# Thought stage of a two-layer decoder: mean from row sums, up layer on the centred state, halves of 256 columns, scales stored as rows

## The edit

- Mean: ScalarE's copy of the down layer's result also sums each row; the row sums, spread to the two sequences (`picked`), give the state's mean in one small product, to which the mean of the constant part is added (`fixed_mean`, `base_mean`).
- The up layer runs on the centred state times gamma. The inverse root is applied to its turned result on VectorE, with a bias (`bias`) that holds beta's share, which goes along as a further row of `tT`, and `d1_b`; Gelu then writes `hT`.
- Up layer, turns, Gelu and down layer are in two halves of 256 columns, with banks and semaphores of their own.
- Ternary weights: clipped by VectorE while they are kept from PSUM, all of them (ScalarE kept half of them before); their turns stand at two places of a step.
- Scales: turned to rows, copied, stored in DRAM and loaded back broadcast to all partitions, in place of products of ones with diagonal matrices.
- The start: turns of x2 first, the last token's column copied out of them; gate, columns1 and rows1 are loaded in the block before; gate products at other places.

The diff, cut to its core (most removed lines stand in the functions above):

```diff
-            for n in range(GROUPS):
-                sp.dma_start(early["d1b"][n * PAD:(n + 1) * PAD, :], dram["d1b"][n:n + 1, :].to_broadcast([PAD, D]))\
-                    .then_inc(early_in["d1b"], 16)
+            sp.dma_start(early["d1b"][:], dram["d1b"]).then_inc(early_in["d1b"], 16)
             sp.dma_start(d1[:], dram["d1"]).then_inc(d1_in, 16)
+            sp.dma_start(W["gate"][:], dram["gate"]).then_inc(second_in, 16)
+            sp.dma_start(W["columns1"][:], dram["columns1"]).then_inc(second_in, 16)
+            sp.dma_start(W["rows1"][:], dram["rows1"].to_broadcast([128, 4 * D])).then_inc(second_in, 16)
             sp.dma_start(d2[:], dram["d2"]).then_inc(d2_in, 16)
...
+        ternary = []
+        for l in range(1, K_STEPS + 2):
+            if l > 1:
+                ternary += [(l, "before", 2, l - 2, 0, tw), (l, "before", 2, l - 2, 1, up0)]
+            if l <= K_STEPS:
+                ternary += [(l, "behind", 1, l - 1, 0, up1 if l == 1 else tw), (l, "behind", 1, l - 1, 1, turn1)]
+        def groups(l, place):
+            return [(n, g) for n, g in enumerate(ternary) if g[0] == l and g[1] == place]
...
+            def rows(k):
                 if k >= 2:
...
+                    sp.wait_ge(low, 2 * (k - 2) + 1)
                 sp.dma_start(w1_rows[k % 2][:], dram["w1"][k]).then_inc(w1_in[k % 2], 16)
+                if k >= 2:
+                    sp.wait_ge(low, 2 * (k - 2) + 2)
                 sp.dma_start(w2_rows[k % 2][:], dram["w2"][k]).then_inc(w2_in[k % 2], 16)
...
+            rows(0)
+            rows(1)
+            sp.wait_ge(part_full[1], 1)
...
+            for k in range(K_STEPS):
+                if k + 2 < K_STEPS:
+                    rows(k + 2)
+                sp.wait_ge(scales_kept, k + 1)
+                sp.dma_start(dram["scales"][k], rows_of_scales[:, k, :]).then_inc(scales_out, 16)
+                sp.wait_ge(scales_out, 16 * (k + 1))
+                flat = dram["scales"][k].rearrange("j p -> (j p)").rearrange("(o n) -> o n", o=1)
+                sp.dma_start(W["s1"][:, k * 512:(k + 1) * 512], flat[:, 0:512].to_broadcast([128, 512])).then_inc(second_in, 16)
+                sp.dma_start(W["s2"][:, k * 128:(k + 1) * 128], flat[:, 512:640].to_broadcast([128, 128])).then_inc(second_in, 16)
...
             def sum_parts(l):
...
+                for i in range(2):
+                    pe.wait_ge(parts_ready[i], l + 1)
+                    for c in range(2 * i, 2 * i + 2):
+                        mm = pe.matmul(sums[:, c * B:(c + 1) * B], parts[:, c * 128:(c + 1) * 128], pick[:], start=True, stop=True)
                 mm.then_inc(sum_full, 1)
...
+            gate_done = [0]
+            def gate(count):
+                for piece in range(gate_done[0], gate_done[0] + count):
+                    b, i, c = piece // 8, piece // 4 % 2, piece % 4
...
+                    if piece % 8 == 7:
+                        mm.then_inc(gate_full, 1)
+                gate_done[0] += count
+            def turn_ternary(l, place):
+                for n, (_, _, which, k, m, dst) in groups(l, place):
+                    if dst is tw:
+                        pe.wait_ge(gate_kept, B)
+                    if n >= 2:
+                        pe.wait_ge(tw_read, n - 1)
+                    pe.wait_ge(low, 2 * k + which)
+                    rows = wb1[:].rearrange("p j n -> p (j n)") if which == 1 else wb2[:]
                     for j in range(8):
...
+                        mm = pe.transpose(dst[:].bitcast(BF16)[:, j * 128:(j + 1) * 128],
                                           rows[:, (8 * m + j) * 128:(8 * m + j + 1) * 128], identb[:])
                     mm.then_inc(tw_full, 1)
...
             for b in range(B):
                 for c in range(NC):
...
+                    mm = pe.transpose(up[b][:, c * 128:(c + 1) * 128], x2[:, b, c * 128:(c + 1) * 128], ident[:])
                 mm.then_inc(x2_turned, 1)
...
+            pe.wait_ge(consts, 5)
+            pe.wait_ge(first.sem, first.at(0, "th"))
+            pe.matmul(stats[:, 0:NC * B], mean_of[:], thT[:], start=True, stop=True).then_inc(mean_full, 1)
+            gate(1)
+            pe.wait_ge(first.sem, first.at(0, "sq"))
+            pe.matmul(stats[:, NC * B:2 * NC * B], mean_of[:], sq[:], start=True, stop=True).then_inc(var_full, 1)
+            gate(4)
+            pe.wait_ge(first.sem, first.at(0, "t"))
             square(square_w, agg_in, 0)
...
+            pe.matmul(stats[:, 0:2 * NC], mean_of[:], vectors[:, 4:6, :].rearrange("p n c -> p (n c)"), start=True, stop=True)\
+                .then_inc(fixed_full, 1)
+            gate(3)
             for l in range(1, K_STEPS + 1):
...
+                sum_parts(l - 1)
+                for i in range(2):
+                    pe.wait_ge(chain.sem, chain.at(l - 1, f"picked{i}"))
+                    if l == 1:
+                        pe.wait_ge(fixed_ready, 1)
+                    mm = pe.matmul(means, mean_of[:], picked[:, i, :], start=(i == 0), stop=(i == 1))
+                mm.then_inc(mean_full, 1)
+                if l == 2:
+                    gate(2)
+                pe.wait_ge(chain.sem, chain.at(l - 1, "sq"))
+                pe.matmul(stats[:, NC * B:2 * NC * B], mean_of[:], sq[:], start=True, stop=True).then_inc(var_full, 1)
...
+                pe.wait_ge(chain.sem, chain.at(l - 1, "t"))
+                for i in range(2):
+                    if l == 2 and i == 1:
+                        pe.wait_ge(tw_read, 1)
+                    for c in range(NC):
+                        for n in range(GROUPS):
+                            mm = pe.matmul(up[i][n * PAD:(n + 1) * PAD, 0:HALF], tT[:, c, :],
+                                           d1[:, c, n * D + i * HALF:n * D + (i + 1) * HALF],
+                                           start=(c == 0), stop=(c == NC - 1), skip_group_check=True)
+                    mm.then_inc(up_full[i], 1)
+                for i in range(2):
+                    pe.wait_ge(h_ready[i], l)
+                    if i and l > 1:
+                        pe.wait_ge(tw_read, 4 * (l - 1) - 2)
+                    for j in range(2):
+                        mm = pe.transpose(turned[i][:, j * 128:(j + 1) * 128], h[:, (2 * i + j) * 128:(2 * i + j + 1) * 128], ident[:])
+                    mm.then_inc(turn_full[i], 1)
+                if l == 1:
+                    gate(3)
+                turn_ternary(l, "before")
                 if l == 1:
                     pe.wait_ge(d2_in, 16)
...
+                for pair in range(2):
+                    pe.wait_ge(hT_ready[pair], l)
+                    for i in range(2):
+                        for j in (2 * pair, 2 * pair + 1):
+                            for n in range(GROUPS):
+                                mm = pe.matmul(part[i][n * PAD:(n + 1) * PAD, 0:HALF], hT[:, j, n, :], d2[:, 4 * n + j, of_half(i)],
+                                               start=(j == 0), stop=(j == 3), skip_group_check=True)
+                        if pair:
+                            mm.then_inc(part_full[i], 1)
+                if l == 1:
+                    gate(3)
+                turn_ternary(l, "behind")
+                if l > 1:
+                    pe.wait_ge(scales_kept, l - 1)
+                pe.wait_ge(quant.sem, quant.at(l - 1, "clip"))
+                pe.transpose(scale_rows, wscale[:, l - 1, :], ident[:]).then_inc(scales_full, 1)
+            sum_parts(K_STEPS)
+            turn_ternary(K_STEPS + 1, "before")
             pe.wait_ge(last_ready, 1)
             square(square_w, bc_in, K_STEPS + 1)
...
+            for i in range(2):
+                pe.wait_ge(parts_ready[i], K_STEPS + 2)
+            pe.wait_ge(tw_read, len(ternary))
+            pe.wait_ge(tables, 3)
+            for b in range(B):
+                pe.matmul(up[b][:], pick_half[:, b, :], parts[:], start=True, stop=True).then_inc(row_full, 1)
...
+            def keep_parts(l, summed=True):
+                for i in range(2):
+                    act.wait_ge(part_full[i], l + 1)
+                    if summed:
+                        if l:
+                            act.wait_ge(chain.sem, chain.at(l - 1, f"picked{i}"))
+                        act.activation(parts[:, of_half(i)], part[i][:, 0:HALF], ACT.Copy, accum_out=row_sum[:, i:i + 1])\
+                            .then_inc(parts_ready[i], 1)
+                    else:
+                        act.activation(parts[:, of_half(i)], part[i][:, 0:HALF], ACT.Copy).then_inc(parts_ready[i], 1)
...
+            def sum2(k):
                 act.wait_ge(w2_in[k % 2], 16 * (k // 2) + 16)
                 act.wait_ge(abs1, 4 * k + 4)
                 act.activation(gone[:], w2_rows[k % 2][:], ACT.Abs, accum_out=wsum[:, 4:5]).then_inc(abs2, 1)
...
             for b in range(B):
                 act.wait_ge(x2_turned, b + 1)
...
+                act.activation(xT[:, b, :], up[b][:], ACT.Copy).then_inc(x2_kept, 1)
+            sum1(0, range(4))
             keep_parts(0)
```

(166 more changed lines are left out.)

240 lines of the change are left out of this document (73 added, 167 removed).

## The computation

```python
# layer 0, feed-forward; D = 512, hidden 2048, K_STEPS = 4; x is (16, 128, 512)
x_norm = layer_norm(x, in_gamma, in_beta)
thought = x_norm[:, -1, :] @ agg_w + agg_b
for _ in range(K_STEPS):
    t = layer_norm(thought, pn_gamma, pn_beta)      # eps 1e-6
    t = gelu(t @ d1_w + d1_b)                       # exact
    thought = thought + (t @ d2_w + d2_b)
broadcast = (thought @ bc_w + bc_b)[:, None, :]
gate = sigmoid(x @ gate_w + gate_b)
out = layer_norm(x + gate * broadcast, out_gamma, out_beta)
# layer 1, feed-forward: weights, by row
scale = clip(mean(abs(w), axis=-1), 1e-5)
quant = clip(round(w / scale), -1, 1)               # kept as -1, 0, 1 and the scale
```

## Baseline

| | before |
|---|---|
| time, median of 3 runs (lowest to highest) | 522.42 us (520.93 to 536.88) |
| profiled execution, its time | 519.89 us |
| its span, slowest core (all cores) | 518.0 us (507.3 to 518.0) |
| mean granted TensorE clock, slowest core | 0.860 |
| PE busy, share of the span | 396.7 us (77%) |
| DVE busy | 269.2 us (52%) |
| ACT busy | 183.6 us (35%) |
| POOL busy | 115.4 us (22%) |
| DMA traffic | 38.83 MB |

### Profiler output for the unedited kernel

One profiled execution on the slowest core, in us unless ns is written; L12 is line 12 of the kernel. 1 busy time (PEld: TensorE's weight loads), 2 busy tenths in 40 slices (PEclk: granted clock), 3 DMA queues, 4 the chain that ended last, 5 costly groups with the idle time before them and its releaser, 6 DMA issues. The chain is left out here.

```text
span 518.0 us, 5842 instructions; the slowest of 8 cores (507.3 to 518.0 us)
## 1 busy us (share of the span) xinstructions
PE 396.7 (77%) x2048; PEld 229.5 (44%) x2048; DVE 269.2 (52%) x553; ACT 183.6 (35%) x468; POOL 115.4 (22%) x187
## 2 busy tenths in 40 slices
PE   3788989899699999999865999896498992002654
PEld 2466757564244444444333244443395861001231
DVE  0135232332486667676522646555618127997764
ACT  1313322212176556566406355313207500301430
POOL 1101111111054342344210322232700006341001
PEclk9889989899899999999985799998599867555757
DMA  8992000000597000000009934001800000000001
GB/s 200 275 331 100 1 0 0 1 0 1 183 320 250 0 2 0 1 1 1 0 22 319 263 150 163 1 0 47 319 1 2 1 0 0 0 0 1 0 1 40
DMA packets 6572, 38.83 MB, mean 75 GB/s; under 512 B 1616, under 2 KB 1872, under 8 KB 3664
## 3 DMA queue, kind: packets, MB, share of 16 engines
q1 hardware_dynamic: 6544, 38.46, 23.4%
HBM read 37.94 MB, written 0.52 MB: 74 GB/s over the span
## 5 line engine op out<-in xcount | busy, mean ns | idle before, releaser
L780 POOL TENSOR_SCALAR px<-px,xinv 128x512 f32<-128x512 f32 x64 | 43.1, 692 | 75.4 <-DVE xinv L701 75.4
L646 ACT ACTIVATE px<-xs,xmax 128x512 f32<-128x512 f32 x64 | 43.6, 686 | 32.0 <-DVE xmax L696 32.0
L696 DVE TENSOR_REDUCE xmax<-xs 128x1 f32<-128x512 f32 x64 | 41.0, 684 | 26.9 <-PE xs L588 26.9
L596 PEld LDWEIGHTS xt<-identf,px 128*128 128x128 f32 x256 | 28.6, 141 | 21.4 <-issue 19.4
L596 PE MATMUL xt<-identf,px 128*128 128x128 f32 x256 | 34.2, 276 | 3.8 <-ACT pT L640 3.4
L588 PE MATMUL xs<-kx,qx 64*128 64x512 f32 x128 | 31.8, 615 | 0.7 <-ACT qx L656 0.7
L271 PE MATMUL y<-wo,oaT 128*128 128x512 f32 x64 | 31.0, 629 | 0.8 <-DVE oaT L438 0.8
L611 PE MATMUL xo<-pT,vx 128*64 128x512 f32 x128 | 30.8, 604 | 0.9 <-DVE x L726 0.9
L457 POOL TENSOR_SCALAR pa<-pa,ainv 128x128 f32<-128x128 f32 x32 | 11.3, 372 | 89.1 <-DVE ainv L434 89.1
L361 ACT ACTIVATE pa<-pa,amax 128x128 f32<-128x128 f32 x32 | 12.4, 390 | 46.2 <-DVE amax L430 46.2
L1327 PE MATMUL bank<-identf,kT_no 128*128 128x128 f32 x8 | 2.2, 434 | 33.5 <-DVE kT_no L1666 33.5
(11 more groups left out here) (294 smaller groups left out, 844.5 us busy)
## 6 DMA issues: line engine op xcount, KB each, us to landing
d<-dram_d_in SPq DMA_DIRECT2D x2, 4096.0 KB, 24.7
w_rows<-dram_w_in SPq DMA_DIRECT2D x8, 1024.0 KB, 9.4
wo<-dram_wo_in SPq DMA_DIRECT2D x1, 4096.0 KB, 31.1
wk<-dram_wk_in SPq DMA_DIRECT2D x2, 1024.0 KB, 12.7
wv<-dram_wv_in SPq DMA_DIRECT2D x2, 1024.0 KB, 15.8
wq<-dram_wq_in SPq DMA_DIRECT2D x1, 1536.0 KB, 12.4
early_square<-dram_agg_in SPq DMA_DIRECT2D x1, 1024.0 KB, 6.2
gate<-dram_gate_in SPq DMA_DIRECT2D x1, 1024.0 KB, 16.4
```

What stands on the lines that cost most here:

```text
L596: mm = pe.transpose(xt[e].t[:, m * 128:(m + 1) * 128], px[:, t % 4, e, m * 128:(m + 1) * 128], ident[:])
L646: act.activation(px[:, t % 4, e, :], bank.t[:], ACT.Exp, bias=xmax[:, t % 4, e:e + 1], accum_out=xsum[:, t % 4, e:e + 1]).then_inc(bank.dr ...
L696: dve.tensor_reduce(xmax[:, t % 4, e:e + 1], bank.t[:], X, ALU.max, negate=True).then_inc(x_max[e], 1)
L780: pool.tensor_scalar(tile, tile, xinv[:, t % 4, e:e + 1], 1.0, ALU.mult, ALU.mult).then_inc(x_norm[e], 1)
```

## Forecast, written ahead of the run

The thought stage was taken as one serial chain that no engine's throughput bounds. Saving 12.4 us in four steps, plus 3, less about 2 at the end, gave about 13 us: 509.5 us, range 503 to 517.

## Measured

New time over old: 0.969, so faster.

| | before | after |
|---|---|---|
| executions | 520.93 and 522.42 us | 505.44 and 505.59 us |
| ratio, 95% interval | | 0.969 [0.963, 0.975] |
| profiled execution, its time | 519.89 us | 505.44 us |
| its span, slowest core (all cores) | 518.0 us (507.3 to 518.0) | 503.6 us (497.7 to 503.6) |
| mean granted TensorE clock, slowest core | 0.860 | 0.860 |

The kernel is 3.1% faster.

What follows compares the result with a forecast made beforehand.

Steps and rivals of the forecast that it cites:

- State to up layer: Thought-stage step, new state to up layer's first matmul: from 4.39 us to about 1.5 us, saving 2.9.
- Up layer's end to down layer: Thought-stage step, up layer's end to down layer's start: from 2.69 us to 2.0 to 2.3, saving 0.4 to 0.6.
- Down layer's end to state: Thought-stage step, down layer's end to new state: 1.88 us grows by about 0.3, two groups of turns staying ahead.
- the step shown: The traced 16.24 us step from the state at 301.70 to 317.94; net saving 3.1 us a step, 12.4 in four.
- A lower clock and gate products in the first and last step, and a shorter start: Thought stage: gate work moved into idle stretches and the shorter start should give 3 us more.
- The end: End of the thought stage: scales' store and reload, clipping, output rows' wait take about 2 us back.
- The way to the slower side, exposed weight loads at 256 columns: Halves' matmuls: exposed loads cost 4.2 us a step, 17 in all, kernel about 526 us; doubted, slower given 0.05.

## Afterwards

### Why the prediction was right, and where it missed

**What made the kernel faster.** In the four steps of the thought stage the way from a new state to the up layer's first matmul fell from 4.39 to 1.38 us, and a whole step from 16.24 to 12.40; that is 14.0 us in the median core (67.4 to 53.4 us for four steps). With 1.9 us gained at the stage's start, 3.3 lost at its end and about 2 lost in layer 1, the median core's span fell by 11.2 us and the slowest core's by 14.4; the kernel's time fell by 3.1% (about 521.7 to 505.5 us). The gain in the steps took two parts of the change at once. With only the inverse root taken off that way in the kernel before, the time stayed at 1.0002 of before, because TensorE's queue ahead of the up layer, a gate product, sixteen turns and the bias product, lasted just as long. In the kernel before that queue, and not the operand, ended last:

```profile
305.08 1.08 PE L1014 MATMUL up<-early_d1b,identf 128*128 128x512 f32 x2
305.19 0.17 DVE L1152 TENSOR_TENSOR tT<-xn,early_vectors 128x8 f32<-128x8 f32 x1
```

The operand `tT` was written at 305.36, and the bias product ran on to 306.16, where the up layer follows it (306.09; the ends of matmuls are modelled). With all else of the change in place and only the root put back ahead of the up layer, the time stayed at 1.000 of before.

**Why the root alone undoes everything.** With it back, TensorE idled 1.8 to 1.9 us before each up layer, and the up layer then took up to 6.54 us on the slowest core, at a mean granted clock of 0.55, against 3.66 us at 1.00. With three products that nobody reads in that idle time, and the root still ahead, the up layer took 3.66 us again in 28 of 32 cases, and the four steps fell from 68.9 to 59.8 us in the median core; without the root they are 53.4. So of the 15.5 us 9.1 are the clock, and 6.4 are the waiting, less what the changed kernel itself still loses to the clock in its last step. The kernel before did not pay for the clock in its middle steps, as the queued products filled the root's time: a window from 303.60 to 306.09 us there shows TensorE busy for all 2.49 us at 1.00 (columns: window and length; busy and instructions of PE, PEld, DVE, ACT, POOL; granted clock; DMA share, GB/s).

```profile
303.60:306.09 2.49, 2.49 (x21) 1.24 (x19) 1.24 (x6) 1.99 (x5) 0.88 (x2) 1.00 0.02 7
```

The change takes the filling away and the wait with it; only taking away the filling would have won nothing.

The Trainium skill's page "TensorE: Matmul & The Clock Gate", section "HAM oscillation — how this bites in real kernels", says of a kernel whose bursts are parted by DMA waits, 3 to 5 us long in its example, that TensorE is throttled again in each wait and the next tile starts cold. The traces show the same behind shorter waits: with the root back, the up layers of the four steps took 5.09, 6.54, 6.48 and 6.46 us on the slowest core, each behind 1.8 to 1.9 us of idling and begun at half the clock, though a down layer of 3.66 us at the full clock lay between them.

**Point by point.**
- Direction and size: 509.5 us was forecast, in 503 to 517, and a gain of about 13 us. Measured were 505.4 and 505.6 us, and a ratio of 0.969, which is 16.2 us of 522. The direction and the range are right. That the size is only 4 us short is in part luck: the median core's span fell by 11.2 us, on the other side of 13, and single terms below missed both ways.
- State to up layer, forecast at 1.5 us, saving 2.9: measured 1.38, saving 3.0. Right. But its reason was only half the case: the forecast took the root, gamma and beta as what bound this way, and the bias product as one more item. TensorE's queue bound it, 0.7 us beyond the operand, as the kernel before with only its operand made early (saving 0.0 us) shows. And gamma is still on this way in the changed kernel, as one multiplication; the root and beta left it.
- Up layer's end to down layer, forecast to save 0.4 to 0.6 us: it saved 0.93. This is the mis-sized term of the step. The ternary turns fit into the wait for the halves' Gelu, and the wait for the scale product fell away whole. In the kernel before it stood between the up layer's end (309.73) and Gelu (310.82); its part is read from the trace and was not tested by a run of its own:

```profile
309.66 1.12 PE L983 MATMUL ts<-dg,ones 128*128 128x512 f32 x2
```

- Down layer's end to state, forecast at 0.3 us more: 0.06 more. The first half is copied and its rows summed while the second is still computed.
- So the step shown saved 3.84 us and not 3.1. On the median core the two middle steps saved 3.8 each, the first 2.7 and the last 3.7, together 14.0 against 12.4 forecast.
- A lower clock and gate products in the first and last step, and a shorter start, forecast at 3 us together: the start gave 1.9 us (14.2 to 12.3). The low clock did not go: in the changed kernel the last step's up layer takes 5.3 us at 0.68 on all eight cores, behind 1.38 us with TensorE busy for 0.73 of them, and the first step's does on three.
- The end, forecast at 2 us more: 3.3 more (5.1 to 8.4). The cause of 1.9 of these 3.3 us is shown: with the square product put ahead of the last turns, the end fell to 6.5. The scales' way through DRAM, which the forecast named first, does not set it. The other 1.4 us were not separated; the output rows' wait of 0.99 us for the last kept weights is seen in them.
- Not foreseen: layer 1, whose code is the same but for one wait, took 158.9 us in the median core, not 156.9, and from 155.0 to 161.4 on single cores, with the granted clock in its stretches. That took 2 us back in these two traces. In five more traces of the changed kernel and its variants the median core's layer 1 took from 155.2 to 161.3 us, so the 2 us are no fixed cost of the change. Why a core falls on one or the other value is open.
- The way to the slower side, exposed weight loads at 256 columns: it did not come. Up and down layer take 3.66 us each for 64 instructions, against 3.64 for 32 of 512 columns. With the overlap of the halves undone, a middle step took 12.7 us, not 12.4, so it is worth about 0.35 us a step.

The Trainium skill's page "TensorE: Matmul & The Clock Gate", section "Step-by-step: what each phase is for", says that the next weights are loaded while the present matmul runs. The trace agrees: the weight loads of an up layer in halves are busy for 2.05 us, against 1.01 us before, and all lie inside its 3.66 us.

### What to carry to other kernels

Before an operation is taken off a serial chain, look at two ways into the next stage, its operand and its engine's queue: if both end at nearly the same time (here 0.7 us apart), shortening one gives next to nothing. What sits in the queue may also be what holds TensorE's clock, so whoever clears it without shortening the wait gets a slower stage behind the gap; three products a step that nobody reads, put into a gap that can't be closed, were worth 9 us here. And an independent product behind turns that wait for another engine pays for their wait: put what the chain needs next at the head of the queue.

### What the runs showed of the hardware

- With a gap of 1.81 us ahead of the up layer the granted clock fell, in a chain whose other stages kept TensorE busy: 6.54 us instead of 3.66 for the same 64 instructions, at a mean of 0.55, hence almost all at 1.2 GHz and not 2.4. With the same wait filled for 1.54 us, it stayed at 1.00 in 28 of 32 up layers; with the gap, it stayed so in none of 32. Even the 1.38 us with small products ahead of the last step's up layer in the changed kernel were followed by 5.35 us at 0.68, while the same 1.38 us one step before were followed by 3.66 at 1.00.
- Layer 1, with the same code for TensorE, took from 155.0 to 161.4 us on eight cores of one execution. On core 1 (155.1 us) the second 20 us of it show a clock of 1.00 where core 5 (161.4 us) shows 0.93.
